# Kept k and v made in the routing stage, and a dense stage with folded gains

**Profile.** How to read it: one execution, slowest core, us unless ns; L and a number is a source line. 1 busy time by engine, 2 the same in 40 slices (tenths; PEclk the granted TensorE clock), 3 DMA queues, 4 the chain that set the end, 5 groups by cost and what they waited for, 6 DMA issues and landing times. The chain is left out here.

```text
span 3894.3 us, 83893 instructions
## 1 busy us (share of the span) xinstructions
PE 3126.8 (80%) x24298; PEld 2505.2 (64%) x24299; DVE 2539.6 (65%) x9489; ACT 2125.3 (55%) x4547; POOL 805.7 (21%) x949
## 2 busy tenths in 40 slices
PE   7999999967102999889999999958888773999991
PEld 5666666646101888766667666647777671788881
DVE  5666676669786444367777777757777649344446
ACT  6777777766001555467777777744333444344440
POOL 0000000014003111011111111113333225555550
PEclk9999999985555999999999999989999855999995
DMA  1000000002001222155556555520000022222227
GB/s 45 22 22 22 17 22 22 17 14 70 6 0 68 85 87 92 41 177 178 176 176 179 173 179 174 179 86 12 17 22 17 28 88 87 68 74 74 73 70 284
DMA packets 265550, 315.65 MB, mean 81 GB/s; under 512 B 20640, under 2 KB 241696, under 8 KB 264992
## 3 DMA queue, kind: packets, MB, share of 16 engines
q1 hardware_dynamic: 237584, 251.24, 20.5%
q0 software_dynamic: 19200, 52.45, 4.4%
q10 hardware_dynamic: 8592, 10.09, 0.7%
HBM read 252.24 MB, written 61.47 MB: 81 GB/s over the span
## 5 line engine op out<-in xcount | busy, mean ns | idle before, releaser
L585 ACT ACTIVATE att_probs<-att_probs,att_negmax 128x256 f32<-128x256 f32 (+1 forms) x2048 | 848.6, 473 | 163.4 <-DVE att_negmax L739 163.0
L518 PE MATMUL att_probsT_ps<-ident,att_probs 128*128 128x128 f32 x3584 | 559.8, 284 | 45.2 <-ACT att_probs L585 45.0
L518 PEld LDWEIGHTS att_probsT_ps<-ident,att_probs 128*128 128x128 f32 x3584 | 398.7, 142 | 239.6 <-issue 131.1
L1651 ACT ACTIVATE ffn_h<-ffn_h_ps,ffn_b 128x512 f32<-128x512 f32 x256 | 176.4, 689 | 439.1 <-PE ffn_h_ps L1598 439.1
L1737 DVE TENSOR_TENSOR ffn_hT_low<-ffn_h,ffn_hT_high 128x512 fp32r<-128x512 f32 x256 | 200.6, 788 | 328.6 <-ACT ffn_hT_high L1656 328.4
L739 DVE CUSTOM_DVE_ANT_0 att_probs<-att_scores,att_bias 128x256 f32<-128x256 f32 x1024 | 385.1, 420 | 22.6 <-issue 22.6
L750 DVE COPY att_probsT<-att_probsT_ps 128x384 f32<-128x384 f32 (+1 forms) x512 | 317.8, 621 | 78.7 <-PE att_probsT_ps L518 78.7
L1609 PE MATMUL ffn_o_ps<-ffn_w_high,ffn_hT_high 128*128 128x256 f32 x1024 | 298.7, 292 | 85.5 <-DVE ffn_hT_low L1737 70.5
L593 ACT ACTIVATE att_probsT<-att_probsT_ps 128x384 f32<-128x384 f32 (+1 forms) x512 | 275.3, 538 | 162.9 <-PE att_probsT_ps L518 162.5
L739 DVE CUSTOM_DVE_ANT_0 att_probs<-att_scores,att_mask 128x128 f32<-128x128 f32 (+1 forms) x1024 | 316.6, 353 | 25.1 <-issue 25.0
L391 POOL TENSOR_TENSOR att_vareps<-att_meanvar,eps 128x2 f32<-128x2 f32 x64 | 12.3, 192 | 1413.4 <-DVE att_meanvar L677 1413.4
(11 more groups left out here) (269 smaller groups left out, 7199.4 us busy)
## 6 DMA issues: line engine op xcount, KB each, us to landing
att_bias<-in_fside_Bx16xSxS SPq DMA_DIRECT2D x512, 256.0 KB, 2.9
att_ctx<-in_ctx SPq DMA_DIRECT2D x64, 256.0 KB, 3.0
ffn_raw_w<-in_L_ffn_w SPq DMA_DIRECT2D x16, 1024.0 KB, 6.6
combine_row<-rows_out SPq DMA_DIRECT2D x32, 512.0 KB, 11.0
x_res<-in_x SPq DMA_DIRECT2D x32, 256.0 KB, 3.1
rows_in<-L0rows_z SPq DMA_DIRECT2D x32, 256.0 KB, 2.1
rows_out<-ffn_o SPq DMA_DIRECT2D x16, 512.0 KB, 3.3
x_kept<-x_res SPq DMA_DIRECT2D x32, 256.0 KB, 3.1
```

The source lines that it names most:

```text
L518: last = pe.transpose(p_t[h % 2][:, to:to + P], probs[:, h % RING, at:at + P], sh.ident[:])
L585: last = act.activation(out, out, ACT.Exp, bias=negmax[:, h % RING, t:t + 1], scale=-1.0)
L1651: act.activation(h[:, f % 2, :], p_h[f % 2][:], ACT.Gelu_apprx_tanh if moe else ACT.Gelu, bias=b1[j // 2 if moe else 0][:, f:f + 1]).then_ ...
```

**Timings so far.**

- median of 3 runs: 3901.57 us
- profiled execution: 3896.04 us, span 3894.3 us
- mean granted TensorE clock: 0.886
- TensorE busy: 3126.8 us (80%)
- VectorE busy: 2539.6 us (65%)
- ScalarE busy: 2125.3 us (55%)
- GpSimd busy: 805.7 us (21%)

**Task.**

```python
x = x + attention0(layernorm(x), ctx, ctx)                  # causal, Wq Wk Wv Wo
x = x + experts0(layernorm(x))                              # 8 experts of 1024 tokens each, chosen in turn by a top-k of the scores
x = x + block1(layernorm(x), ctx, bias)
x = x + experts1(layernorm(x))                              # top 2 of 8 experts

def block1(x_q, x_kv, bias):                                # bias: (32, 16, 256, 256)
    q, k, v = split(x_q @ Wq.T), split(x_kv @ Wk.T), split(x_kv @ Wv.T)
    p = softmax(q @ k.T / 4 + bias)
    x = x_q + (p @ v) @ Wo.T
    h = gelu(layer_norm(x, g1, be1) @ W1.T + b1)            # 256 to 1024, the dense stage
    x = x + h @ W2.T + b2
    return layer_norm(x, g2, be2)
```

**Change tried.** The context transposes and the k and v projections of the second attention are done in the routing stage, on TensorE between its count sums, and stored to DRAM; the second attention loads k and v of a batch instead of its context. The heads whose transposed probabilities VectorE copies are the odd ones there. In the dense stage the ring becomes four slices with a lag of two; g1 is multiplied into W1 as it is split, be1 into b1 by small products at the start; GpSimd adds be2 to the old x; ScalarE applies the second normalisation; VectorE multiplies by g2 and adds.

```diff
-def attention(nc, sh, layer, slot=None, rows=None):
+def attention(nc, sh, layer, slot=None, rows=None, kept=None):
...
+    if kept:
+        AT = dict(moments=0, aggregate=1, normalise=2, yT=3, q=5, back0=7, back1=9, heads=11, out=13)
...
-    ON_DVE = [h for h in range(H) if h % 2 == 0]
+    ON_DVE = [h for h in range(H) if h % 2 == (1 if kept else 0)]
...
+                def load_kv(n, par):
+
+                    if not fixed(n) or n >= 2:
+                        sp.wait_ge(pv_done, (n - 1) * GROUPS)
+                    sp.dma_start(kT[par][:].rearrange("p t s -> p (t s)"),
+                                 kept[0][bass.ds(n, 1)].rearrange("o p c -> p (o c)")).then_inc(loaded_kv[par], 16)
+                    sp.dma_start(v[par][:].rearrange("p t h k -> p (t h k)"),
+                                 kept[1][bass.ds(n, 1)].rearrange("o p c -> p (o c)")).then_inc(loaded_kv[par], 16)
...
+                            elif h == QUAD and ahead:
+                                load_kv(b + 1, 1 - par)
...
                     if h == 0:
                         read(pe, "q", b - 1)
-                        read(pe, "k", b - 1)
...
+            @block.sync
+            def _(sp):
+                def load_ctx(b):
+                    sp.dma_start(ctx_in[b % 2][:], ctx_dram[b]).then_inc(loaded_ctx[b % 2], 16)
+
+                for b in range(2):
+                    load_ctx(b)
+                sp.dma_start(raw_k[:], sh.dram["L1_xattn_Wk"].rearrange("(t p) n -> p t n", p=P)).then_inc(loaded_w, 16)
+                sp.dma_start(w["v"][:], sh.dram["L1_xattn_Wv"].rearrange("(t p) n -> p t n", p=P)).then_inc(loaded_w, 16)
+                for b in range(B):
+                    if b + 2 < B:
+                        sp.wait_ge(c_turned, b + 1)
+                        load_ctx(b + 2)
+                    sp.wait_ge(k_read, b + 1)
+                    sp.dma_start(sh.k_kept[b], kT[b % 2][:].rearrange("p t s -> p (t s)")).then_inc(k_stored[b % 2], 16)
+                    sp.wait_ge(v_read, b + 1)
+                    sp.dma_start(sh.v_kept[b], v[b % 2][:].rearrange("p t h k -> p (t h k)")).then_inc(v_stored[b % 2], 16)
+                for i in range(2):
+                    sp.wait_ge(k_stored[i], B // 2 * 16)
+                    sp.wait_ge(v_stored[i], B // 2 * 16)
+
+            @block.scalar
+            def _(act):
+                def copy_c(b):
+                    act.wait_ge(c_turned, b + 1)
+                    if b >= 2:
+                        act.wait_ge(v_projected, b - 1)
+                    act.activation(cT[b % 2][:].rearrange("p c s -> p (c s)"), p_c[:], ACT.Copy).then_inc(c_read, 1)
+
+                act.wait_ge(digits_set, len(ROUNDS) + 4)
+                copy_c(0)
+                for b in range(B):
+                    if b + 1 < B:
+                        copy_c(b + 1)
+                    act.wait_ge(k_projected, b + 1)
+                    if b >= 2:
+                        act.wait_ge(k_stored[b % 2], b // 2 * 16)
+                    act.activation(kT[b % 2][:].rearrange("p c s -> p (c s)"), p_k[:], ACT.Copy).then_inc(k_read, 1)
+                    act.wait_ge(v_projected, b + 1)
+                    if b >= 2:
+                        act.wait_ge(v_stored[b % 2], b // 2 * 16)
+                    act.activation(v[b % 2][:, :, :, 0:DK].rearrange("p t h k -> p (t h) k"),
+                                   p_v[:].rearrange("p (g k) -> p g k", k=DK), ACT.Copy).then_inc(v_read, 1)
...
+                pool.wait_ge(loaded_w, 32)
+                for c in range(DT):
+                    for m in range(DT):
+                        pool.tensor_copy(w["k"][:, c, m * P:(m + 1) * P].rearrange("p (r a d) -> p a r d", a=2, d=DK),
+                                         raw_k[:, c, m * P:(m + 1) * P].rearrange("p (a r d) -> p a r d", a=2, d=DK)
+                                         ).then_inc(w_ordered, 1)
...
+                def turn_c(b):
+                    pe.wait_ge(loaded_ctx[b % 2], (b // 2 + 1) * 16)
+                    if b:
+                        pe.wait_ge(c_read, b)
+                    for t in range(QT):
+                        for c in range(DT):
+                            last = pe.transpose(p_c[:, c * S + t * P:c * S + (t + 1) * P],
+                                                ctx_in[b % 2][:, t, c * P:(c + 1) * P], sh.ident[:])
+                    last.then_inc(c_turned, 1)
+
+                def project_k(b):
+                    pe.wait_ge(c_read, b + 1)
+                    if b:
+                        pe.wait_ge(k_read, b)
+                    for m in range(DT):
+                        for c in range(DT):
+                            last = pe.matmul(p_k[:, m * S:(m + 1) * S], w["k"][:, c, m * P:(m + 1) * P],
+                                             cT[b % 2][:, c, :], start=(c == 0), stop=(c == DT - 1))
+                    last.then_inc(k_projected, 1)
+
+                def project_v(b):
+                    if b:
+                        pe.wait_ge(v_read, b)
+                    for t in range(QT):
+                        for c in range(DT):
+                            last = pe.matmul(p_v[:, t * D:(t + 1) * D], cT[b % 2][:, c, t * P:(t + 1) * P],
+                                             w["v"][:, c, :], start=(c == 0), stop=(c == DT - 1))
+                    last.then_inc(v_projected, 1)
+
+                def aside(i):
+
+                    b = i // 2
+                    if i % 2:
+                        project_v(b)
+                    elif b < B:
+                        if b + 1 < B:
+                            turn_c(b + 1)
+                        project_k(b)
+
+                PER_ROUND = len(ROUNDS) + 1
...
                         pe.matmul(p_count[:, 0:width], ones16[:], rhs, start=True, stop=True).then_inc(count_summed, 1)
+                        if n < PER_ROUND:
+                            aside(e * PER_ROUND + n)
...
+                pe.wait_ge(w_ordered, DT * DT)
+                turn_c(0)
+                for e in range(E - 1):
                     expert(e)
+                for i in range((E - 1) * PER_ROUND, 2 * B):
+                    aside(i)
...
-    HRING, LAG = (4, 2) if moe else (2, 1)
+    HRING, LAG = 4, 2
...
-                        pe.wait_ge(z_done, n + 1)
+                        pe.wait_ge(normal[0], n + 1)
...
+                    pe.wait_ge(loaded, 96)
+                    pe.wait_ge(loaded_w, 64)
+                    for f in range(NF):
+                        for c in range(DT):
+                            last = pe.matmul(p_h[0][:, f:f + 1], raw[c][:, f * P:(f + 1) * P], column["be1"][:, c:c + 1],
+                                             start=(c == 0), stop=(c == DT - 1))
+                    last.then_inc(b1_summed, 1)
                     pe.wait_ge(w_low, PIECES)
+                    pe.wait_ge(b1_folded, 1)
...
-                    act.activation(pieces("high", i)[k], raw[k], ACT.Copy).then_inc(w_high, 1)
+                    gain = 1.0 if moe or k >= DT else column["g1"][:, k:k + 1]
+                    act.activation(pieces("high", i)[k], raw[k], ACT.Copy, scale=gain).then_inc(w_high, 1)
+
+                def normalise(n):
+
+                    act.wait_ge(shift_known, n + 1)
+                    for t in range(BT):
+                        last = act.activation(r[:, t, :], r[:, t, :], ACT.Identity, bias=shift_by[:, t:t + 1],
+                                              scale=rstd[:, 1, t:t + 1])
+                    last.then_inc(r_normal, 1)
...
+                        if not moe and f == ROWS_AT - 1 and there(n - 1):
+                            normalise(n - 1)
...
-                    def affine_rows(n, par):
-
-                        scale(pool, n, 0, z[par][:], affine["g1"])
-                        move(pool, n, 0, z[par][:], affine["be1"], z_done)
+                    def shift_old(n, par, turn):
+
+                        pool.wait_ge(loaded_x[par], (turn + 1) * 16)
+                        pool.tensor_tensor(x_old[par][:], x_old[par][:], affine["be2"][:].broadcast_to([P, BT, D]),
+                                           ALU.add).then_inc(x_shifted, 1)
...
+                        if there(n):
+                            shift_old(n, j % 2, e)
...
-                    dve.tensor_tensor(pieces("low", i)[k], raw[k], pieces("high", i)[k].bitcast(F32), ALU.subtract
-                                      ).then_inc(w_low, 1)
+                    if moe or k >= DT:
+                        dve.tensor_tensor(pieces("low", i)[k], raw[k], pieces("high", i)[k].bitcast(F32), ALU.subtract
+                                          ).then_inc(w_low, 1)
+                    else:
+                        dve.scalar_tensor_tensor(pieces("low", i)[k], raw[k], column["g1"][:, k:k + 1],
+                                                 pieces("high", i)[k].bitcast(F32), ALU.mult, ALU.subtract
+                                                 ).then_inc(w_low, 1)
...
```

(104 more changed lines are left out.)

34 lines of the change are left out of this document (16 added, 18 removed).

**Predicted.** It took TensorE as nearly full in the second attention, with VectorE limiting the gain, and summed -128 - 8 - 88 - 4 + 35 + 6 = -187 us across second attention, dense stage and routing, to 3715 us, range 3645 to 3785.

**Outcome.** The edit saved 4.1% of the run time.

The change took 3741.04 us (3737.52 to 3744.52, 4 runs) against 3900.15 us; the ratio is 0.9594, with a 95% interval of 0.9578 to 0.9611. That is 159 us less. The profiled execution's span is 3741.0 us with a mean granted clock of 0.91.

The account below looks back on a forecast made before the run.

Parts of the forecast that it names:

- attention: Second attention: 4 us less a batch over 32 batches, 128 us, and 8 us more from a shorter start.
- dense stage: Dense stage: 16 blocks at 5.5 us less each, 88 us, and 4 us at the start.
- routing: Routing stage: a cost of 35 us for the added work and 6 us for loading and ordering the weights.
- 6 us of TensorE's path a batch: Second attention: context transposes and their wait 2.1 us, v projection 2.0 us, k projection 1.9 us leave TensorE's path.
- the 2.1 us: Second attention: context transposes and the wait for the context's transfer, together, counted per batch as TensorE's path.
- 4 us of it: Second attention: gain taken per batch instead of the full 6 us, VectorE being estimated to need 22 us.
- 8 us for a shorter start: Second attention: a further saving of 8 us from its shorter start, beside the 128 us over the batches.
- 25.5 us: Dense stage: forecast time a block, from 31 us, with the expert stage's ring of four at 24 us.
- The 4 us at the start of the stage: Dense stage: a saving of 4 us at its start, beside 88 us over 16 blocks.
- each pair of rounds pushed by 2.8 us: Routing stage: at half clock k transposes and projection take 5.2 us, v 4.0 us; 32 pairs cost 90 us.
- term of 35 us for the clock: Routing stage: cost taken instead of 90 us, as the extra work should raise the clock for part of it.
- the pieces fit at full clock: Routing stage: k's 2.6 us with transposes and v's 2.0 us fit into TensorE's waits of 3.2 us a round.

**Why the prediction was right, and where its steps were wrong.**

The changed kernel takes 3741.0 us where 3900.2 us were measured beside it. Forecast were 3715 us, with a range of 3645 to 3785 us: the direction and the range held, and three of its terms were off: attention (136 us forecast, 107 us with the start), dense stage (92 us forecast, 56.5 us) and routing (41 us of cost forecast, 10.8 us, of which 6.5 us are the stage's own). The first two gave 65 us less than forecast and the third cost 30 us less, so nearly half of the error cancelled; that 3715 us came as near as 26 us is in part luck.

**Main cause.** Two independent parts of the change make the kernel faster. With k and v kept from the routing stage, and the dense stage as it was, the kernel took 3794.2 us, 107 us less than before; the dense stage's change brings the other 53 us. In the second attention this is the work of the k and v projections taken from TensorE: with about as much projection work put back into other places the kernel took 3850.5 us, 109.5 us more. (The change also gives other heads to VectorE and moves the small jobs of a batch to other heads; neither was measured by itself.) In the dense stage it is the work taken from VectorE, by the folding of gains and shifts and the normalisation handed to ScalarE, together with the later places of VectorE's last two operations: with these and the short ring the kernel took 3747.7 us, with the ring of four and none of the folding 3789.4 us.

**Second attention: right mechanism, one term worth nothing.** The forecast counted 6 us of TensorE's path a batch, 2.1 us of them for the context transposes and the wait for their transfer, and took 4 us of it, because VectorE would hold the rest. The stage gave 104.2 / 32 = 3.3 us a batch. What failed is the count of the 2.1 us as part of TensorE's path. The trace of before shows the place, TensorE and the DMA queue in order of time:

```profile
2009.52 0.37 SPq L327 DMA_DIRECT2D att_ctx<-in_ctx  x1
...
2010.65 0.66 PE L518 MATMUL att_probsT_ps<-ident,att_probs 128*128 128x128 f32 x4
...
2012.76 0.65 PE L432 MATMUL att_misc<-ident,att_ctx 128*128 128x128 f32 x4 [1.46 <-DMA att_ctx<-in_ctx]
...
2013.25 1.04 PE L518 MATMUL att_probsT_ps<-ident,att_probs 128*128 128x128 f32 x8
```

The context's load is issued at 2009.52 us and TensorE waits for it until 2012.76 us; the transposes of the probabilities of heads 0 and 1 follow without any wait. The changed kernel in the same place, at the start of a batch:

```profile
2004.38 0.69 DVE L694 TENSOR_TENSOR x_res<-att_row,x_res 128x512 f32 x1
...
2004.93 1.09 PE L542 MATMUL att_probsT_ps<-ident,att_probs 128*128 128x128 f32 x8
2005.12 0.42 DVE L701 BATCH_NORM_STATS2 att_stats<-x_res 128x6 f32 x1
...
2005.79 0.42 DVE L767 CUSTOM_DVE_ANT_0 att_probs<-att_scores,att_bias 128x256 f32<-128x256 f32 x1
...
2006.60 1.77 ACT L611 ACTIVATE att_probs<-att_probs,att_negmax 128x256 f32<-128x256 f32 x4 [0.30 <-DVE att_negmax L767]
...
2007.63 0.65 PE L542 MATMUL att_probsT_ps<-ident,att_probs 128*128 128x128 f32 x4 [1.61 <-ACT att_probs L611]
```

Now TensorE waits 1.61 us for the exponentials of 2006.60 us; they wait for VectorE, whose maximum of 2005.79 us stands behind the residual addition and the statistics of the next rows. The wait for the context had covered this one. With 1.47 us of transposes a batch put back into the place the kernel took 3740.2 us, the same time, so 1.5 of the 2.1 us were worth nothing. The rest, 0.6 us, was not put back; as 26.6 us of waits over 28 batches, just under 1 us each, still stood in that run, it would have fitted too. What was left were the k and v projections, 1.9 and 2.0 us of TensorE a batch before, and 3.3 us came. The forecast's 4 us had about the right size for a wrong reason: it let VectorE hold the batch everywhere, but some 3.8 us more on TensorE in two other places came back with 3.4 us. Its 8 us for a shorter start were 2.6 us.

**Dense stage: the ring was a small part.** The forecast compared the dense stage's 31 us a block with the 24 us of the experts, whose ring is four, and took 25.5 us; 26.7 us came, 56.5 us in all and not 92. The ring of four without the folding brought 4.8 us. What kept TensorE waiting is VectorE, which falls behind once a block. The kernel before, VectorE and then GpSimd in order of time:

```profile
2785.84 2.21 DVE L1737 TENSOR_TENSOR ffn_hT_low<-ffn_h,ffn_hT_high 128x512 fp32r<-128x512 f32 x1 [0.82 <-ACT ffn_hT_high L1656]
2787.98 3.42 DVE L1514 TENSOR_TENSOR ffn_r<-ffn_r,ffn_be 128x1024 f32<-128x1024 f32 x1
2791.53 3.15 DVE L1823 TENSOR_TENSOR x_res<-ffn_x_old,ffn_r 128x1024 f32 x1
2794.60 0.68 DVE L1737 TENSOR_TENSOR ffn_hT_low<-ffn_h,ffn_hT_high 128x512 fp32r<-128x512 f32 x1
```

```profile
2787.58 2.73 POOL L1514 TENSOR_TENSOR ffn_z<-ffn_z,ffn_be 128x1024 f32<-128x1024 f32 x1
2790.28 3.32 POOL L1699 TENSOR_TENSOR x_res<-x_res,ffn_b 128x1024 f32 x1
```

The addition of be2 and the one to the old x stand behind one another, 3.42 and 3.15 us, and 6.6 us pass before VectorE turns to the next low half, for which TensorE waits 4.13 us. These two and the low half ahead of them (2.21 us, where the one behind them takes 0.68 us) are so long because they meet GpSimd: the first ends 1.1 us after GpSimd's operation of 2787.58 us does (2790.31 us), about the 1.21 us that such an operation takes alone. That is as the Trainium skill has it in "SBUF — State Buffer", section "Who interferes with whom": a VectorE instruction with two SBUF inputs and a GpSimd instruction that reads SBUF take turns at a shared port for their whole length, and the trace agrees. The change takes the be2 addition and the normalisation from VectorE and splits the rest over slices 6 and 7. The changed kernel:

```profile
2721.73 2.34 DVE L1914 TENSOR_TENSOR ffn_hT_low<-ffn_h,ffn_hT_high 128x512 fp32r<-128x512 f32 x1 [0.82 <-ACT ffn_hT_high L1821]
2723.99 3.42 DVE L1998 TENSOR_TENSOR ffn_r<-ffn_r,ffn_g 128x1024 f32<-128x1024 f32 x1
```

```profile
2721.12 2.39 POOL L1871 TENSOR_TENSOR x_res<-x_res,ffn_b 128x1024 f32 x1 [11.18 <-DVE ffn_z L1966]
2723.47 2.85 POOL L1865 TENSOR_TENSOR ffn_x_old<-ffn_x_old,ffn_be 128x1024 f32<-128x1024 f32 x1
```

Of three collisions a block two are left: the low half, 2.34 us, and the multiplication by g2, which took 1.21 us in the kernel before and takes 3.42 us here, ending 1.1 us behind GpSimd's addition of be2 (2723.47 + 2.85 = 2726.32 us). The addition to the old x is back at 1.21 us.

The pair of long additions in a row is not the whole cause. With the ring of four and VectorE's parts in the new places, but no folding, both additions took 1.2 us, while the multiplication by g2 took 3.42 us and the low halves beside it 2.21 and 2.87 us; VectorE was busy 274.6 of 360 us as before, and 4.8 us came. It took less work for VectorE, 18.4 us a block where it had 23.6 us, to bring most of the gain. Whether it is the amount of work or where it stands was not separated further.

The forecast counted some 19 us of VectorE a block, which is about what was measured, and no collision. With GpSimd's addition cut down to four elements, which leaves the addition of be2 out, the multiplication took 1.21 us and the kernel 3708.7 us, 32.4 us less, 2.0 us a block. So the missing 1.2 us a block are more than covered by the collision.

A part of this price is the clock. In the kernel before, TensorE stood 4.13 us until 2795.33 us, and from 2796 to 2800 us the granted clock was 0.57; in the changed kernel it stood 1.96 us until 2706.30 us, and from 2706 to 2710 us the clock was 0.57. Over 360 us of the dense stage the clock is 0.93 before, 0.95 after the change, and 1.00 in the run without the be2 addition, whose waits are no longer than 0.9 us. At 0.95 a tenth of the time is at 1.2 GHz, an estimated 18 us lost in 13.5 blocks, up to 1.3 us a block, if TensorE sets the pace all the time.

"Perfetto Trace Analysis" of the Trainium skill says under "Optimizing Scalar/DVE Operations" that moving work between VectorE and GpSimd might not help as they share a read port; here the addition of be2 moved that way costs up to these 32 us against not having it at all. The normalisation that went to ScalarE, 27.0 us in 360 us, stands on an engine that is busy 180.1 of them; what it costs there was not measured by itself.

The 4 us at the start of the stage did not come: the normalised rows no longer go through GpSimd, but the column loads of g1 and be1 and the sums for b1 push the first rows back as far (from the last maximum of the attention to the first transposes of rows 37.5 us before, 38.4 us after).

**Routing: the clock rose at once.** The forecast took 41 us, with the half clock for part of the stage and each pair of rounds pushed by 2.8 us. The stage's end came 10.8 us later: 4.3 us had come before the stage began, 3.5 us more come at its start, as TensorE waits for the ordered weights (9.02 us below), and 4.6 us in the chain, less 1.6 us behind the last count. The stage's own share is 6.5 us, and 6.1 to 8.7 us over the eight traces with this routing stage. Mis-sized most is the term of 35 us for the clock: behind the start the stage grew by 4.6 - 1.6 = 3.0 us. The changed kernel's first rounds in order of time:

```profile
993.65 1.09 PE L1196 MATMUL balanced_cT_ps<-ident,balanced_ctx 128*128 128x128 f32 x4 [9.02 <-POOL balanced_wk L1182]
...
994.53 0.21 PE L1235 MATMUL balanced_count_ps<-balanced_count,balanced_ones 128*128 128x1 bf16 x1
...
996.46 3.58 PE L1206 MATMUL balanced_k_ps<-balanced_cT,balanced_wk 128*128 128x256 f32 x8
...
999.88 0.17 PE L1235 MATMUL balanced_count_ps<-balanced_count,balanced_ones 128*128 128x15 bf16 x1
```

The first k projection runs at the half clock, 3.58 us, and the count sum behind it comes at 999.88 us, 2.1 us after VectorE had the count (996.59 + 1.16 = 997.75 us). From 1000 to 1012 us the granted clock is 1.00, which is 2.4 GHz, and 0.95 over the stage, in which TensorE is busy 150.7 of 221 us; before the change it was 0.50, 1.2 GHz, throughout, and TensorE busy 19.9 of 217 us. At the full clock k takes 1.9 us and v 2.0 us, and the count sums behind them wait for VectorE, not for TensorE. The rest of the 4.6 us was not followed round by round; at 1157 us, in a stretch with a granted clock of 0.92, one v projection took 3.49 us again. The forecast had said that the pieces fit at full clock, which they did, and gave this too little weight.

**What to carry to other kernels.**

Work of an engine that waits in a dependent chain (here TensorE between two counts of a routing) is nearly free room for work of a stage where the engine is full; 107 us were left after the some 7 us that it cost there. When a wait is taken out of a full stage, look at what stands behind it in order of time: if the next instruction waits for another engine, the wait was only a cover. Before a ring is deepened, look for what makes its producer late, count VectorE's two-input operations at the length that they have beside GpSimd, and look at the clock behind each long wait.

**What was not expected.**

The small pieces of work between the count sums were followed by a granted clock of 0.95 over the routing stage, where it had been 0.50, so that they made room for themselves. And an operation of VectorE that takes 1.21 us alone takes 3.42 us if GpSimd has begun one of 2.7 to 2.9 us just before it; which one it is changed from kernel to kernel: the be2 addition in the kernel before, the g2 multiplication with the ring alone and in the changed kernel. And waits of the same total were not worth the same: with the folding and the short ring TensorE waited 26.3 us of 360 us for low halves, at most 0.9 us at a time, at a granted clock of 1.00; in the changed kernel it waited 25.9 us for sums, up to 2.3 us at a time, at 0.95.
